# A five-stage graph and attention kernel: semaphores cleared in the next stage, the last value store by SP, the first keys' weights split in the first layer, the adjacency loaded in the second layer

## The chip, the core and the metric

The kernel runs on one core of one Trainium2 chip. The metric is the device time of one execution in microseconds. The time given for a kernel is the median of its runs; the profile is of one further execution with a time of its own.

## What is computed

```python
xn = layernorm(x)                                  # x: 1250 nodes x 1024
# two graph layers, 20000 edges, sorted by destination
h   = relu(xn @ W_self0 + mean_of_neighbours(xn) @ W_neigh0 + b0)
gnn =      h  @ W_self1 + mean_of_neighbours(h)  @ W_neigh1 + b1
# attention with feature maps, 16 heads of 64, 256 features
q, k, v = heads(xn @ w_qkv)
f(z)  = exp(z @ proj - max(z @ proj))
mix   = (f(q) @ (f(k).T @ v)) / (f(q) @ sum(f(k)) + 1e-6)
x = x + gnn + mix @ w_out + b_out
# feed-forward, 8-bit activations, ternary weights, a convolution of 3 taps
x = x + bit_linear(silu(conv(bit_linear(layernorm(x), w1))), w2)
```

Means of neighbours are products with a dense 1250 x 1250 matrix of edge counts, which the kernel builds itself.

## The kernel before

The program is five stages, one function each, and each holds one block with a hand-written queue of instructions for each engine. Nothing is scheduled by a tool: within an engine the order is that of the code, and semaphores order the engines against each other. `stage_nodes` normalizes and turns the nodes, computes V and stores it in DRAM, and builds the count matrix. `stage_sage0` is the first graph layer, `stage_attention` the attention, `stage_sage1` the second layer, `stage_tail` the output projection and the feed-forward part. Products are made exact by splitting each operand in a high and a low part (`_hi` on ScalarE or GpSimd, `_lo` on VectorE) and adding three matmuls, `exact_product`, L141 to L143.

At the end of a stage (L83 to L92, class `Pool`) the block ends in a drain of each engine and a barrier; then `close` has GpSimd clear the stage's semaphores and calls a second barrier. So nothing of the next stage is issued before the clearing is over. What follows are the four seams, numbered in order.

Seam 1. In `stage_nodes` GpSimd issues the thirty stores of V (L315 to L318), two staging buffers in turn. `stage_sage0` begins with products of `W_neigh0`, already split; SP's first loads are the bias and the first two panels of `W_self0` (L796), and ScalarE and VectorE split the first of these before they keep the first product (`keep_p`).

Seam 2. `stage_sage0` walks over eight panels `f` of 128 output features, three column tiles `t` each. For each tile VectorE forms `mean` and `pre` (L946, L951), ScalarE the relu `h_hi` (L883), VectorE `h_lo` (L957), all three `mean` and `pre` pairs ahead of the three `h_lo`, and SP stores both parts once the low one is ready (L833 to L836). In the last panel SP loads the first keys' weights over the buffer of feed-forward weights. `stage_attention` splits them (L1369, L1393), and TensorE waits for that before its first product (L1512).

Seam 3. `stage_attention` takes eight head pairs. In the last one GpSimd, after copying the next layer's weights, waits for TensorE's last projections and issues ten loads of the count matrix from DRAM (five pairs of tiles, 112 and 13 partitions each, 6.25 MB in all), and only then splits the attention output (`split_att`, L1200 to L1205). ScalarE's `keep_out` (L1325 to L1328) waits for an earlier `split_att`, TensorE's last products wait for `keep_out`; each `split_att` waits for the store of the one before. TensorE ends with six of the ten products of `stage_sage1`'s first pass. SP's last act is to wait for all stores.

`stage_sage1` makes four passes `j` of 256 columns. A pass has ten products with the neighbours' weights, then, for each of ten tiles, a product with the self weights (L141 to L143) and twenty matmuls with the count matrix (L1852, L1854). SP loads weights, biases and `x_in` there; GpSimd only adds two biases (L1745). ScalarE splits the self weights after the eighth product (`S_AFTER`), VectorE too (L1788).

Seam 4 leads to `stage_tail`, whose first loads are issued by GpSimd (L1995) and SP.

## Time and profile before

| | |
|---|---|
| Median of 3 runs | 1526.57 us (1525.92 to 1529.47) |
| Profiled execution, its own time | 1526.37 us |
| Its span, first to last instruction | 1523.9 us |
| Mean granted TensorE clock | 0.983 |
| TensorE busy | 1429.2 us, 94% of the span |
| VectorE, ScalarE, GpSimd busy | 741.9, 604.0, 310.6 us |

Seams lie near 161 to 166, 492 to 501, 998 to 1008 and 1316 to 1319 us. A busy TensorE is not one at its peak, since matmuls overlap in their pipeline and its clock is granted at one of two levels; where it idles, the view of waits names the releaser. Queues of engines (PEq, SPq, POOLq, DVEq) stand for their sequencers: drains, semaphore operations and the issue of DMAs.

### The profile page before, as it was taken

The page shows a single profiled execution, that of the slowest core. Times are in us where ns is not written, and L with a number is a line of the kernel's source. Part 1 is how long each engine was busy: PE and PEld are TensorE (multiplying, and loading weights), DVE is VectorE, ACT ScalarE, POOL GpSimd, SP SyncE. Part 2 cuts the span into 40 slices and gives each one's busy share as a digit, 9 for nine tenths or more (in the row PEclk, how much of TensorE's full clock was granted, in tenths as well). Part 3 has the DMA queues.
Part 4 walks back from the last instruction along what each step waited for, and adds up shares of the span by engine and source line. Part 5 has one row for each costly group of instructions (what it writes and reads, how often), then busy time and mean ns, then how long its engine had stood idle before and what let it go on. Part 6 is the DMA issues. An engine that isn't in the chain of part 4 may idle for free. (4 is left out here: it accounts for less than half of the span.)

```text
span 1523.9 us, 25315 instructions
## 1 busy us (share of the span) xinstructions
PE 1429.2 (94%) x9802; PEld 1351.8 (89%) x9802; DVE 741.9 (49%) x1513; ACT 604.0 (40%) x1333; POOL 310.6 (20%) x350
## 2 busy tenths in 40 slices
PE   6999899999999899999999999679999999889986
PEld 5799899999998799999999998669999999767764
DVE  7678133131413365765765765422222313367677
ACT  3388212121322366666666766411111111224434
POOL 2011000000000337447447446310000000000012
PEclk9999999999999899999999999889999999999999
DMA  9231623231412602202202205951211213653313
GB/s 234 44 98 35 203 70 110 70 109 63 137 49 94 160 8 79 65 28 79 65 28 80 65 15 177 282 154 49 64 56 52 67 55 88 172 155 81 104 46 95
DMA packets 138848, 140.39 MB, mean 92 GB/s; under 512 B 41188, under 2 KB 125970, under 8 KB 138364
## 3 DMA queue, kind: packets, MB, share of 16 engines
q1 hardware_dynamic: 133577, 119.80, 26.9%
q0 software_dynamic: 5168, 19.19, 4.6%
q8 instruction: 68, 1.11, 0.3%
q14 instruction: 35, 0.29, 0.1%
HBM read 94.77 MB, written 44.19 MB: 91 GB/s over the span
## 5 line engine op out<-in xcount | busy, mean ns | idle before, releaser
L1282 ACT ACTIVATE att_feat<-att_ps_z,att_neg_max 125x256 f32<-125x256 f32 x320 | 132.0, 479 | 117.2 <-DVE att_neg_max L1404 67.2
L1404 DVE TENSOR_REDUCE att_neg_max<-att_ps_z 125x2 f32<-125x512 f32 x160 | 103.2, 682 | 57.3 <-PE att_ps_z L1527 56.6
L1225 POOL TENSOR_TENSOR att_k_lo<-att_feat,att_k_hi 125x512 fp32r<-125x512 f32 x80 | 107.9, 1370 | 3.2
L141 PE MATMUL sage_ps_p<-graph_wide_hi,turned_hi 128*125 128x256 f32 x320 | 91.2, 285 | 6.2 <-PEq L92 4.8
L1852 PE MATMUL sage_ps_a<-late_p,late_adj 125*125 125x256 f32 x400 | 96.5, 281 | 0.0
L1854 PE MATMUL sage_ps_a<-late_p,late_adj 125*125 125x256 f32 x400 | 96.4, 281 | 0.0
L1766 ACT ACTIVATE sage_mean<-sage_ps_a,all_inv_col 125x256 f32<-125x256 f32 x40 | 19.0, 474 | 182.0 <-PE sage_ps_a L1854 182.0
L142 PE MATMUL sage_ps_p<-graph_wide_lo,turned_hi 128*125 128x256 f32 x320 | 91.0, 284 | 0.0
L141 PE MATMUL sage_ps_s<-late_ws_hi,turned_hi 128*125 128x256 f32 x320 | 89.9, 281 | 1.1 <-DVE late_ws_lo L1788 1.1
L143 PE MATMUL sage_ps_p<-graph_wide_hi,turned_lo 128*125 128x256 f32 x320 | 90.9, 284 | 0.0
L142 PE MATMUL sage_ps_s<-late_ws_lo,turned_hi 128*125 128x256 f32 x320 | 89.8, 281 | 0.0
L143 PE MATMUL sage_ps_s<-late_ws_hi,turned_lo 128*125 128x256 f32 x320 | 89.7, 280 | 0.0
L1808 DVE TENSOR_TENSOR sage_mean<-sage_mean,sage_x_in 125x256 f32<-125x256 f32 x40 | 17.0, 426 | 146.9 <-ACT sage_mean L1766 146.9
L141 PE MATMUL sage_ps_p<-late_wn_hi,turned_hi 128*125 128x256 f32 x272 | 77.3, 284 | 10.1 <-DVEq L1826 10.1
L1028 PE MATMUL sage_ps_n<-graph_adj,sage_p_lo 125*128 125x418 f32 (+1 forms) x240 | 84.5, 352 | 0.0
L1026 PE MATMUL sage_ps_n<-graph_adj,sage_p_hi 125*128 125x418 f32 (+1 forms) x240 | 84.4, 352 | 0.0
L1211 POOL CAST att_v_hi<-att_raw_v 125x1280 fp32r<-125x1280 f32 x8 | 10.1, 1263 | 360.7 <-DMA att_raw_v<-v 350.6
L1512 PE MATMUL att_ps_g<-turned_hi,att_wk_hi 128*128 128x418 f32 (+1 forms) x192 | 71.8, 374 | 8.9 <-DVE att_wk_lo L1393 8.9
L143 PE MATMUL sage_ps_p<-late_wn_hi,turned_lo 128*125 128x256 f32 x272 | 76.9, 283 | 0.0
L142 PE MATMUL sage_ps_p<-late_wn_lo,turned_hi 128*125 128x256 f32 x272 | 76.9, 283 | 0.0
L1852 PEld LDWEIGHTS sage_ps_a<-late_p,late_adj 125*125 125x125 f32 x400 | 74.3, 186 | 0.0
L1854 PEld LDWEIGHTS sage_ps_a<-late_p,late_adj 125*125 125x125 f32 x400 | 74.3, 186 | 0.0
(322 smaller groups left out, 4536.3 us busy)
## 6 DMA issues: line engine op xcount, KB each, us to landing
sage_raw_f<-in_L_ffn_w SPq DMA_DIRECT2D x16, 512.0 KB, 3.9
adj_dram<-graph_adj SPq DMA_DIRECT2D x1, 5468.8 KB
late_adj<-adj_dram POOLq DMA_DIRECT2D x5, 1093.8 KB, 10.1
att_raw_v<-v SPq DMA_DIRECT2D x8, 625.0 KB
oT_hi<-att_att_hi SPq DMA_DIRECT2D x40, 125.0 KB, 1.7
oT_lo<-att_att_lo SPq DMA_DIRECT2D x40, 125.0 KB, 1.9
sage_x_in<-in_x SPq DMA_DIRECT2D x40, 125.0 KB
mid<-sage_mid SPq DMA_DIRECT2D x40, 125.0 KB
```

Source lines behind the costliest of these rows:

```text
L141: pe.matmul(out, lh, rh, start=first, stop=False)
L142: pe.matmul(out, lh, rl, start=False, stop=False)
L143: last = pe.matmul(out, ll, rh, start=False, stop=final)
L1026: pe.matmul(ps_n[t][:, 0:WIDTH[t]], p_hi[0:M, a, at], adj[0:M, a, cols(t)], start=(a == 0), stop=False)
L1028: last = pe.matmul(ps_n[t][:, 0:WIDTH[t]], p_lo[0:M, a, at], adj[0:M, a, cols(t)], start=False, stop=(a == NT - 1))
L1225: nc.gpsimd.tensor_tensor(k_lo[0:M, t % 2, :], feat[0:M, t % 2, :], k_hi[0:M, t % 2, :].bitcast(F32), ALU.subtract).then_inc(k_ready, 1)
L1282: last = nc.scalar.activation(feat[0:M, t % 2, h * NF:(h + 1) * NF], ps_z[t % 2][0:M, h * NF:(h + 1) * NF], ACT.Exp, bias=neg_max[0:M, t % ...
L1404: nc.vector.tensor_reduce(neg_max[0:M, t % 2, :], ps_z[t % 2][0:M, :].rearrange("p (h f) -> p h f", h=2), AX_X, ALU.max, negate=True).then ...
L1512: pe.matmul(out, w_hi[n][:, k, :], xT_hi[:, k, cols(t)], start=(k == 0), stop=False)
L1766: nc.scalar.activation(mean[0:M, t % 2, :], ps_a[t % 2][0:M, 0:PW], ACT.Copy, scale=inv_col[0:M, t:t + 1]).then_inc(mean_ready, 1)
L1852: pe.matmul(ps_a[t % 2][0:M, 0:PW], adj[0:M, t // 2, a, of(t)], p_hi[a], start=(a == 0), stop=False)
L1854: last = pe.matmul(ps_a[t % 2][0:M, 0:PW], adj[0:M, t // 2, a, of(t)], p_lo[a], start=False, stop=(a == NT - 1))
```

## The change

1. `close` is cut in two. A stage's semaphores are now cleared by GpSimd inside the next stage's block (`before.clear()`), and the second barrier is left out between stages.
2. The thirtieth store of V is issued by SP, with a semaphore of its own.
3. The first keys' weights are loaded one panel earlier in `stage_sage0`, into a part of `wide` that is free after the last product with `W_neigh0`, and split there in the last panel, by ScalarE ahead of the feed-forward pieces and by VectorE ahead of the last tiles. Attention's first product reads them there, so some of attention's tiles are placed elsewhere in SBUF.
4. In the last panel of `stage_sage0` VectorE does `h_lo` of a tile right after its `pre`, and SP stores `h_hi` without waiting for `h_lo` (in all panels).
5. The count matrix is loaded by GpSimd at the start of `stage_sage1`, the sum of the biases after the third pair; SP waits for attention's stores there, in the last pass, and GpSimd at the start.

```diff
-        stack.callback(self.close)
+    def clear(self):
+        self.nc.clear_and_free_semaphores(self.sems)
     def close(self):
-        if self.sems:
-            self.nc.clear_and_free_semaphores(self.sems)
-            self.nc.all_engine_barrier()
+        self.clear()
+        self.nc.all_engine_barrier()
...
             sp.wait_ge(src_in, 16)
+            t, at, _ = unit(UNITS - 1)
+            sp.wait_ge(v_kept, UNITS)
+            sp.dma_start(v_dram[tile(t), at], v_kept_at[0:M, (UNITS - 1) % 2, 0:at.stop - at.start]).then_inc(v_last_out, 16)
...
-            for u in range(UNITS):
+            for u in range(UNITS - 1):
                 t, at, _ = unit(u)
                 pool.wait_ge(v_kept, u + 1)
...
-        next_raw = space.over("next_raw", "raw_f", [P, KC, P], F32)
+        next_hi, next_lo, next_raw = (t[:, :, PW:PW + P] for t in wide)
...
-                if f == NF_PAN - 1:
-                    sp.wait_ge(f_seen, 2 * f + 2)
-                    sp.dma_start(next_raw[:, :, :], panel(w_next, 0)).then_inc(next_in, 16)
+                if f == NF_PAN - 2:
+                    sp.wait_ge(p_done, NCH * NT)
+                    sp.dma_start(next_raw, panel(w_next, 0)).then_inc(next_in, 16)
                 for t in range(CT):
+                    sp.wait_ge(h_hi_ready, f * CT + t + 1)
+                    sp.dma_start(hT_hi_dram[f * P:(f + 1) * P, cols(t)], h_hi[:, t, 0:WIDTH[t]].bitcast(F32)).then_inc(h_out[t], 16)
                     sp.wait_ge(h_ready, f * CT + t + 1)
-                    sp.dma_start(hT_hi_dram[f * P:(f + 1) * P, cols(t)], h_hi[:, t, 0:WIDTH[t]].bitcast(F32)).then_inc(h_out[t], 16)
                     sp.dma_start(hT_lo_dram[f * P:(f + 1) * P, cols(t)], h_lo[:, t, 0:WIDTH[t]].bitcast(F32)).then_inc(h_out[t], 16)
...
+        @block.gpsimd
+        def _(pool):
+            before.clear()
...
+                if f == NF_PAN - 1:
+                    act.wait_ge(next_in, 16)
+                    nc.scalar.copy(next_hi, next_raw).then_inc(next_hi_ready, 1)
                 ffn_piece(2 * f)
...
+                if f == NF_PAN - 1:
+                    dve.wait_ge(next_hi_ready, 1)
+                    nc.vector.tensor_tensor(next_lo, next_raw, next_hi.bitcast(F32), ALU.subtract)
+                    for t in range(CT):
+                        before_relu(f, t)
+                        low_part(f, t)
+                else:
+                    for t in range(CT):
+                        before_relu(f, t)
+                    for t in range(CT):
+                        low_part(f, t)
...
-            sp.wait_ge(att_out, 32 * HP * STEPS + 32)
...
             pool.sem_inc(att_out, 32)
+            before.clear()
             pool.wait_ge(blank, 2)
             split_v(0)
...
-                    pool.wait_ge(z_done, HP * 2 * NT)
-                    pool.wait_ge(kv_added, HP * NT + 2)
-                    pool.wait_ge(g_done["q"], HP * CT)
-                    for i in range(PAIRS):
-                        spread_dma(pool, adj[:, i, :, :].bitcast(F32), adj_dram[:, :, 2 * i * M:2 * (i + 1) * M], adj_in[i])
                 for s in (0, 1):
                     split_att(hp, s)
...
-            for n, there, what in (("k", k_first_in, k_first), ("q", raw_in["q"], raw["q"])):
-                act.wait_ge(there, 16)
-                nc.scalar.copy(w_hi[n][:, :, :], what[:, :, :]).then_inc(w_hi_ready[n], 1)
+            act.wait_ge(raw_in["q"], 16)
+            nc.scalar.copy(w_hi["q"][:, :, :], raw["q"][:, :, :]).then_inc(w_hi_ready["q"], 1)
...
-            for n in "kq":
-                split_w(n, 0)
+            dve.sem_inc(w_hi_ready["k"], 1)
+            split_w("q", 0)
...
+                hi, lo = k_first if start_up else (w_hi[n], w_lo[n])
...
-            pe.wait_ge(blank, 2)
+            pe.sem_inc(w_ready["k"], 1)
             gemm("k", 0, 0, CT * KC, start_up=True)
...
+        BIAS_AFTER = 3
...
                 if last:
+                    sp.wait_ge(att_out, 32 * HP * STEPS + 32)
                     sp.wait_ge(w_ready["n"], NPAN)
...
-            pool.wait_ge(bias_in, 32)
-            nc.gpsimd.tensor_tensor(bias[:, :], bias[:, :], bias2[:, :], ALU.add).then_inc(bias_ready, 1)
+            pool.wait_ge(att_out, 32 * HP * STEPS + 32)
+            for i in range(PAIRS):
+                if i == BIAS_AFTER:
+                    pool.wait_ge(bias_in, 32)
+                    nc.gpsimd.tensor_tensor(bias[:, :], bias[:, :], bias2[:, :], ALU.add).then_inc(bias_ready, 1)
+                spread_dma(pool, adj[:, i, :, :].bitcast(F32), adj_dram[:, :, 2 * i * M:2 * (i + 1) * M], adj_in[i])
+            before.clear()
```

`stage_tail` clears the second layer's semaphores after GpSimd's first loads, and alone still closes with a clearing and a barrier.

## Rows read from the trace of the kernel before

**Rows 1.** Waits of TensorE, whole span: releaser, us in total, times, longest.
```profile
PE sage_ps_p L141 <- DVEq L1826: 10.1, 1, 10.1
...
PE att_ps_o L141 <- ACT att_den L1328: 7.1, 2, 5.4
...
PE att_ps_g L141 <- DVE late_p L1476: 1.6, 1, 1.6
...
PE sage_ps_s L141 <- DVE late_ws_lo L1788: 1.1, 1, 1.1
```

**Rows 2.** Instructions of two lines (barriers): duration min/median/max in ns, first and last start.
```profile
L154 POOLq DRAIN  x1: 4222/4222/4222, 160.4 to 160.4; - x1
...
L154 ACTq DRAIN  x1: 228/228/228, 161.2 to 161.2; - x1
...
L154 PEldq EVENT_SEMAPHORE  x1: 51/51/51, 164.8 to 164.8; - x1
...
L92 PEldq EVENT_SEMAPHORE  x5: 51/51/51, 165.7 to 1523.9; - x5
```

**Rows 3.** Timeline at seam 1: start, us, engine, line; idle before and releaser.
```profile
156.70 0.55 POOL L318 DMA_DIRECT2D v<-nodes_v_st  x1 [3.17 <-ACT nodes_v_st L564]
...
165.82 0.55 PE L141 MATMUL sage_ps_p<-graph_wide_hi,turned_hi 128*125 128x256 f32 x1 [4.78 <-PEq L92]
...
172.92 0.42 DVE L901 TENSOR_TENSOR sage_p_lo<-sage_ps_p,sage_p_hi 125x256 fp32r<-125x256 f32 x1
```

**Rows 4.** Stretches: length, busy PE, PEld, DVE, ACT, POOL (instructions); PEclk, DMA, GB/s.
```profile
165.80:172.00 6.20, 6.18 (x30) 6.20 (x31) 0.22 (x1) 1.30 (x2) 0.00 (x0) 0.52 0.90 254
180.00:190.00 10.00, 10.00 (x87) 10.00 (x86) 1.69 (x4) 1.49 (x4) 0.00 (x0) 1.00 0.83 245
501.00:507.00 6.00, 5.98 (x19) 5.76 (x20) 1.83 (x2) 1.57 (x2) 0.00 (x0) 0.57 0.55 152
970.00:981.00 11.00, 9.24 (x43) 9.02 (x44) 4.60 (x4) 2.48 (x6) 0.45 (x1) 0.52 1.03 243
1007.90:1012.00 4.10, 4.09 (x21) 4.09 (x22) 0.00 (x0) 0.00 (x0) 0.00 (x0) 0.58 0.94 291
```

**Rows 5.** Timeline at seam 2, ScalarE, SP's queue and TensorE.
```profile
493.42 0.55 ACT L883 ACTIVATE sage_h_hi<-sage_pre 128x414 fp32r<-128x414 f32 x1 [3.21 <-DVE sage_pre L951]
...
496.25 0.46 SPq L836 DMA_DIRECT2D hT_lo<-sage_h_lo  x1
...
501.02 0.69 PE L1512 MATMUL att_ps_g<-turned_hi,att_wk_hi 128*128 128x418 f32 x1 [8.95 <-DVE att_wk_lo L1393]
```

**Rows 6.** Timeline, end of attention and seam 3, four engines.
```profile
960.14 0.94 POOL L117 DMA_DIRECT2D late_adj<-adj_dram  x1 [15.27 <-PE att_ps_z L1527]
...
968.42 0.36 ACT L1325 COPY att_num<-att_ps_o 64x250 f32<-64x250 f32 x1 [4.57 <-POOL att_att L1200]
...
998.27 0.42 DVE L1476 TENSOR_TENSOR late_p<-att_ps_g,late_p 125x256 fp32r<-125x256 f32 x1 [2.40 <-ACT late_p L1377]
...
1007.91 0.58 PE L141 MATMUL sage_ps_p<-late_wn_hi,turned_hi 128*125 128x256 f32 x1 [10.07 <-DVEq L1826]
```

**Rows 7.** DMA by queue (packets, MB, share), 974 to 980 us, then 1007 to 1018.
```profile
q0 software_dynamic: 289, 1.25, 88.1%
q1 hardware_dynamic: 241, 0.23, 14.2%
...
q1 hardware_dynamic: 2240, 3.02, 90.3%
```

**Rows 8.** Timeline, splits of weights of 128x2048 elements on VectorE and ScalarE.
```profile
953.62 2.28 DVE L1471 TENSOR_TENSOR late_wn_lo<-later_next_raw,late_wn_hi 128x2048 fp32r<-128x2048 f32 x1
...
1015.69 1.92 ACT L1751 CAST late_ws_hi<-late_raw_s 128x2048 fp32r<-128x2048 f32 x1
...
1017.63 4.42 DVE L1788 TENSOR_TENSOR late_ws_lo<-late_raw_s,late_ws_hi 128x2048 fp32r<-128x2048 f32 x1 [1.39 <-ACT late_ws_hi L1751]
```

**Rows 9.** Costliest groups, one of them: busy us, mean ns of one, idle before.
```profile
L1225 POOL TENSOR_TENSOR att_k_lo<-att_feat,att_k_hi 125x512 fp32r<-125x512 f32 x80 | 107.9, 1370 | 3.2
```

More of the change, by code:

```diff
@@ L776, in stage_sage0 @@
         next_in = m.sem("next_in")
+        next_hi_ready = m.sem("next_hi_ready")
         f_in = m.sem("f_in")
@@ L1084, in stage_attention @@
         m.take(h_out)
-        m.take([k_first_in])
-        adj_in = [m.sem(f"adj_in{i}") for i in range(PAIRS)]
         raw_in = {n: m.sem(f"raw_{n}_in") for n in "qkvp"}
@@ L1154, in _ @@
             load_p(0)
-            for i in range(2):
-                sp.wait_ge(v_out[i], 16 * 3 * NT // 2)
+            for i, stores in enumerate((3 * NT // 2, 3 * NT // 2 - 1, 1)):
+                sp.wait_ge(v_out[i], 16 * stores)
             load_v(0)
@@ L1511, in gemm @@
                     out = ps_g[bank][:, 0:WIDTH[t]]
-                    pe.matmul(out, w_hi[n][:, k, :], xT_hi[:, k, cols(t)], start=(k == 0), stop=False)
-                    pe.matmul(out, w_hi[n][:, k, :], xT_lo[:, k, cols(t)], start=False, stop=False)
-                    last = pe.matmul(out, w_lo[n][:, k, :], xT_hi[:, k, cols(t)], start=False, stop=(k == KC - 1))
+                    pe.matmul(out, hi[:, k, :], xT_hi[:, k, cols(t)], start=(k == 0), stop=False)
+                    pe.matmul(out, hi[:, k, :], xT_lo[:, k, cols(t)], start=False, stop=False)
+                    last = pe.matmul(out, lo[:, k, :], xT_hi[:, k, cols(t)], start=False, stop=(k == KC - 1))
                     if k == KC - 1:
@@ L1657, in stage_sage1 @@
         ps_s = [m.bank(f"ps_s{i}") for i in range(2)]
-        m.take(adj_in)
+        m.take([att_out])
+        adj_in = [m.sem(f"adj_in{i}") for i in range(PAIRS)]
         raw_in = {n: m.sem(f"raw_{n}_in") for n in "ns"}
@@ L1872, in whose, with stage_tail @@
     return next(g for g, (a, b) in enumerate(GROUPS_T) if a <= min(u + 1, LAST_T) < b)
-def stage_tail(nc, codes, between, rest, w_out, mid_dram, oT_hi_dram, oT_lo_dram, conv_w, conv_b, w1T_dram, w2T_dram, out,
+def stage_tail(nc, codes, between, rest, before, w_out, mid_dram, oT_hi_dram, oT_lo_dram, conv_w, conv_b, w1T_dram, w2T_dram, out,
                ident, ident_b, unit_w, w_parts, out_raw2, o, mid_out):
@@ L2001, in _ @@
                 pool.dma_start(cb[:, :], conv_b.rearrange("(c p) -> p c", p=P)).then_inc(c_in, 16)
+            before.clear()
             for u in range(ALONE):
@@ L2489, in program @@
     att = Space(nc, "att", later.at)
-    adj_in = stage_attention(nc, att, w_qkv, proj, xT_hi, xT_lo, ident, v_dram, oT_hi, oT_lo,
-                    hT_hi, hT_lo, next_raw, W_neigh1, w1_hi["n"], w1_lo["n"], p_parts, v_out, h_out, k_first_in, k_first,
-                    adj1, adj_dram)
+    attention, att_out = stage_attention(nc, att, sage0, w_qkv, proj, xT_hi, xT_lo, ident, v_dram, oT_hi, oT_lo,
+                    hT_hi, hT_lo, next_raw, W_neigh1, w1_hi["n"], w1_lo["n"], p_parts, v_out, h_out, k_first)
+    assert graph.place["wide_hi"] >= att.place["att_lo"] and att.place["kT_1"] >= graph.place["wide_lo"] + 4 * (KC * 2 * PW - P)
     assert att.place["wq_lo"] == late.place["adj"] and att.at <= p_at + 8 * PW * (NT - FILL)
```

95 lines of the change are left out of this document (48 added, 47 removed).

## The prediction, made blind

> **What bounds the kernel now.** I read the waits of TensorE first. It is busy most of the span, and what it loses lies at the seams between stages: 10.1 us before the first product of the second graph layer, 7.1 us in two waits for ScalarE's `att_den` at the end of attention, 1.6 us for `late_p`, 1.1 us for `late_ws_lo` [rows 1]. A stage ends with every engine draining and a barrier; then GpSimd clears the semaphores and a second barrier follows. TensorE passes the first at 164.8 and the second at 165.7 us, so clearing costs 0.9 us at a seam [rows 2]. The chain of waits at each seam says what ends last there [rows 3, 5, 6], and the table by stretches adds what idling leaves behind: the granted clock was 0.52 of full from 165.8 to 172 us, 0.57 from 501 to 507, 0.52 from 970 to 981, 0.58 from 1007.9 to 1012, each just after TensorE had stopped, and 1.00 once it ran on [rows 4]. Those are stretches at 1.2 instead of 2.4 GHz; they cost 3.0, 2.6, 4.4 (0.48 of 9.24 us busy) and 1.7 us of work.
>
> **Seam 1, value projection to first layer.** GpSimd's drain took 4.22 us after its last store of V, while ScalarE's was over at 161.4 [rows 2]. With that store on SP, GpSimd's last one is the one at 156.70 [rows 3], and the same drain ends by 161. SP's queue is empty there; the store waits for the same copy and costs it half a microsecond. ScalarE then ends last: release at about 161.55 for 164.8, less 0.9 for clearing; TensorE starts at 161.7 instead of 165.82 [rows 3]: **-4.1**. It stopped at 161.04 (165.82 less 4.78), so it idles 0.7 us and I expect the clock to hold: **-3.0**. What is late next: the third product needs bank 0 back, and the split that frees it stands behind the split of the first self weights, whose load is issued at the stage's start. That split ended at 173.34, 7.6 us after the release [rows 3]; shifted it ends at 169.2. At full clock a product of 24 matmuls takes 2.8 us (87 matmuls in 10 us [rows 4]), so TensorE is there at 167.4: **+1.8**. Sum **-5.3**, between -4.1 (clock falls, no new wait) and -7.1.
>
> **Seam 2, first layer to attention.** TensorE stops at 492.07 (501.02 less 8.95 [rows 5]). It waits for stores, two barriers, and the split of the first keys' weights on ScalarE and VectorE. The change does that split inside the last feature panel, where the copy and the subtraction (estimates, half of the 1.92 and 2.28 us that twice the size takes [rows 8]) stand ahead of work that waits for TensorE anyway; uncovered they would cost 2.1 us. The last relu ends at 493.97 [rows 5]; its low part takes about as long as the relu, 0.6, its store is issued at 494.6 and is off SP at 495.1, for 496.71 now (496.25 plus 0.46 [rows 5]). I allow 0.8 us for SP's branch, the barrier and the start, so TensorE begins near 495.9 instead of 501.02: **-5.1**. It idles 3.8 us, still long enough for the clock to fall in some of the places above; I take 1.7 us lost where 2.6 are lost now: **-0.9** (0 to -2.6). GpSimd clears the first layer's semaphores at attention's start, about 1 us, while it would only wait for V. Sum **-6.0**, between -4.0 and -7.7.
>
> **End of attention and seam 3.** GpSimd issues ten adjacency loads from 960.14 on, ahead of its `split_att` work [rows 6]. Three things hang on that. ScalarE's `keep_out` waits 4.57 us for `att_att` until 968.42 [rows 6]; without the loads it goes on at about 963.9, and TensorE's 5.4 us wait [rows 1] becomes 0.7: **-4.7**. The idle that halved the clock until 981 goes, and the stores of the attention output no longer land late, so `late_p` is not waited for: **-4.4** and **-1.6**. And the stage need not wait for GpSimd's last splits and stores: TensorE stops at 997.84 and restarts at 1007.91 [rows 6]; in the changed kernel VectorE's last split (ended at 998.69, 0.85 us later [rows 6]) ends last, so I take 0.85, 0.1 for the barrier and 0.85 until the first product: 1.8 us idle, **-8.3**, and the clock holds at the start of the second layer, **-1.7**. These make -20.7.
>
> **What the moved loads cost.** The same 6.25 MB now start with the second layer, beside SP's loads of the first self weights (1,024 rows of 1 KB), two biases and more. In 6 us with both queues at work, GpSimd's queue moved 289 packets and 1.25 MB, SP's 241 packets and 0.23 MB [rows 7]; alone, SP's queue moved 2,240 packets in 11 us, 204 a microsecond [rows 7]. So a packet of one alternates with a packet of the other, and SP's small ones lose. GpSimd issues three pairs (3.75 MB) before it waits for the bias: 18 us at that rate. SP's weights get 723 packets in that time and 120 or so before it; the rest follow in 1 us, and they land about 19 us after the release. Then 1.92 us on ScalarE, and 2.28 on VectorE, as `late_wn_lo` took [rows 8]: ready at 23.4. TensorE has done its four products 0.85 + 11.3 = 12.2 us after the release: it waits 11.2 instead of 1.1, **+10.1**, and idles long enough to halve the clock again, **+2**. Bounds: 0, if SP's load is over before the other begins, and +17 if the alternation lasts until its last packet (1,024 at 241 in 6 us: 25 us), which it would with all five pairs issued. I take the alternation, which a row shows. Queued behind the wait are, on ScalarE and VectorE, the splits of the last two products; the stores and loads of the first output tiles come behind two more megabytes of weights on SP, which could cost 8 us more if the adjacency is still under way then. The adjacency itself is needed after one more product and is there. The page "DMA: Bandwidth & Descriptors" of the Trainium skill says in its section "Queues, rings and completion order" that an engine serves its queues in turn, a whole packet of typically 9 to 17 descriptors each time. If SP's turn were that long, its 64 rows an engine would need a few turns only, and the sum would be that of the first rival.
>
> One price changes for the better: the bias sum moves behind the third pair. Now it runs on GpSimd beside `late_ws_lo`, which takes 4.42 us there and 2.28 for the same shape elsewhere [rows 8]. The Trainium skill, "GPSIMD Engine Reference", Specifications, says that the two engines share an SBUF interface, with contention for VectorE instructions with two SBUF inputs. The trace agrees by 2.1 us; if the bias sum still met the split, that much would come on top.
>
> **Seam 4, second layer to tail.** Only the clearing goes: **-0.9** (0 to -0.9), since the first loads of the tail start that much earlier.
>
> **Sum.** -5.3 - 6.0 - 20.7 + 12.1 - 0.9 = -20.8 us. The profiled execution took 1526.37 us (span 1523.9), within 0.2 of the median 1526.57 of the runs shown. Forecast: 1526.4 - 20.8 = **1505.5 us**.
>
> **Rivals.**
> *The loads don't disturb each other:* the weights are in before GpSimd's packets start to flow. For it: SP issues first, and GpSimd's descriptors may take microseconds to begin. Against it: the alternation in the row. It gives 1505.5 - 12.1 = 1493.4; chance 0.22.
> *The contention bites twice:* after the weights, the first tiles' stores and `x_in` loads also queue behind weights in 1-KB packets while pairs four and five flow; 8 us more, 1514; or the bounds above. Chance 0.15.
> *A seam does not shrink:* the barrier stays where it was, since a drain or a store that I can't see ends as late as the one removed. Seams 1 to 4 without their -4.1, -5.1 and -8.3 would give 1523, within the measurement's reach. For it: a wait is put down to one releaser only. Against it: the drains listed one by one [rows 2]. Chance 0.04.
> *Slower:* attention's tiles are placed elsewhere in SBUF. If GpSimd's `att_k_lo`, 80 of them at 1.37 us [rows 9], on which the key half of each head pair hangs, ran slower at the new place, each 0.26 us more would eat 21 us; from 0.32 us each on, the kernel is over 0.3% slower, around 1535. Nothing in the trace says that a place matters, only instructions that run beside each other. Chance 0.03.
>
> **How the numbers follow.** Forecast 0.56, rivals 0.22, 0.15, 0.04 and 0.03. 0.3% (4.6 us) is about what a measurement of this kernel can tell from no change. Faster by more: 0.56 + 0.22 + 0.15 = 0.93; within: 0.04; slower: 0.03. The range takes in the first rival with its clock terms (1492) and the double contention (1515).
>
> **What would show it.** Seam 1: TensorE's first product of the first layer under 1 us after its last of the stage before, at clock 1.00, and a wait of about 2 us for `sage_p_lo` before the third product. Seam 2: start about 4 us after the stop, with no wait for `att_wk_lo`. Attention's end: waits for `att_den` of 0.7 and 1.6 us, no wait for `late_p`, clock 1.00. Second layer: start 1.8 us after the stop; a wait of about 11 us for `late_ws_lo`, and SP's load of `late_raw_s` landing near 19 us after the release. If that wait is near 1 us and no other grows, the first rival holds. Wrong altogether would be: a clock that falls although TensorE barely idles, a new wait in the last panel of the first layer, or longer instructions in attention.

## The result, and the profile after

| | Kernel before | Changed kernel |
|---|---|---|
| Time, median of five runs each | 1526.57 us (1523.84 to 1529.47) | 1513.63 us (1511.30 to 1517.85) |
| Ratio, 95% interval | | 0.9917 [0.9894, 0.9940] |
| Profiled execution, its own time | 1526.37 us | 1517.85 us |
| Span of it | 1523.9 us | 1516.0 us |

The change is worth 12.9 us by the medians. The profiled execution of the changed kernel is the slowest of its five runs: its first stage, which the change does not touch until its last store, ended 3.5 us later than in the profile of before (TensorE stops at 165.22 less 0.72 = 164.50 us, for 161.04). Mostly for that reason the two spans differ by only 7.9 us.

TensorE's waits in the changed kernel, the longest and those at the places of the change (engine, tile and line, what is waited for: us in total, times, longest):

```profile
PE sage_ps_s L144 <- DVE sage_mid L1841: 12.6, 2, 8.3
PE nodes_ps_w L706 <- DVE nodes_part L411: 7.1, 1, 7.1
...
PE att_ps_g L1532 <- PEq L1642: 4.2, 1, 4.2
...
PE tail_ps_x L144 <- PEq L1668: 2.4, 1, 2.4
PE att_ps_o L144 <- ACT att_den L1350: 2.4, 2, 1.7
PE sage_ps_p L144 <- DVE sage_p_lo L917: 2.0, 1, 2.0
...
PE sage_ps_p L144 <- DVEq L1854: 1.6, 1, 1.6
...
PE sage_ps_a L1880 <- DMA late_adj<-adj_dram: 1.5, 1, 1.5
```

Where [rows 1] had 10.1 us at the second layer's start there are 1.6, where it had 7.1 for `att_den` there are 2.4, and `late_p` and `late_ws_lo` are not waited for at all. In their place stand 12.6 us for `sage_mid`, in the second layer's first output tiles. The seams themselves, from the timeline (start, duration, what, and in brackets the engine's idle time before it and what released it):

```profile
163.67 0.30 SPq L301 DMA_DIRECT2D v<-nodes_v_st  x1
...
165.22 0.36 PE L144 MATMUL sage_ps_p<-graph_wide_hi,turned_hi 128*125 128x256 f32 x1 [0.72 <-PEq L157]
...
173.12 0.38 PE L144 MATMUL sage_ps_p<-graph_wide_hi,turned_hi 128*125 128x256 f32 x1 [2.00 <-DVE sage_p_lo L917]
...
496.84 0.72 PE L1532 MATMUL att_ps_g<-turned_hi,graph_wide_hi 128*128 128x418 f32 x1 [4.18 <-PEq L1642]
...
984.90 0.38 PE L144 MATMUL sage_ps_p<-late_wn_hi,turned_hi 128*125 128x256 f32 x1 [1.62 <-DVEq L1854]
```

They answer to [rows 3, 5, 6]: 0.72 us idle for 4.78, 4.18 for 8.95, 1.62 for 10.07. The granted clock in the stretches that matter (length, busy us and instructions of PE, PEld, DVE, ACT, POOL, then PEclk, DMA share, GB/s), as in [rows 4]:

```profile
174.40:177.80 3.40, 3.40 (x18) 3.40 (x17) 0.00 (x0) 0.18 (x1) 0.00 (x0) 0.50 0.92 372
496.84:502.00 5.16, 5.16 (x15) 4.92 (x16) 0.45 (x1) 1.39 (x2) 0.00 (x0) 0.50 0.73 185
959.40:966.30 6.90, 5.21 (x25) 4.95 (x25) 4.60 (x4) 2.05 (x6) 3.94 (x7) 0.51 0.12 41
970.00:981.00 11.00, 11.00 (x96) 11.00 (x94) 2.94 (x5) 2.39 (x7) 2.41 (x4) 1.00 0.14 47
984.90:1016.00 31.10, 27.70 (x228) 27.17 (x228) 5.17 (x8) 4.83 (x8) 9.84 (x11) 1.00 1.01 245
1017.50:1024.30 6.80, 5.86 (x27) 5.86 (x28) 0.85 (x2) 0.00 (x0) 0.00 (x0) 0.50 1.04 218
1031.10:1037.90 6.80, 3.07 (x14) 3.07 (x15) 2.55 (x6) 0.00 (x0) 0.00 (x0) 0.50 0.30 96
```

The clock holds over the third seam, as forecast, but it is at 1.2 GHz in shorter stretches after the waits for `sage_p_lo`, at seam 2, before the end of attention, and twice in the second layer's first tiles. The DMA engines are full (share 1.01 on average) from 984.9 to 1016 us.

The second layer's start, in the changed kernel's timeline:

```profile
984.51 0.38 SPq L1711 DMA_DIRECT2D late_raw_s<-in_L_gnn_W_self  x1
...
991.68 1.91 ACT L1779 CAST late_ws_hi<-late_raw_s 128x2048 fp32r<-128x2048 f32 x1 [0.41 <-DMA late_raw_s<-in_L_gnn_W_self]
993.62 2.29 DVE L1816 TENSOR_TENSOR late_ws_lo<-late_raw_s,late_ws_hi 128x2048 fp32r<-128x2048 f32 x1 [1.90 <-ACT late_ws_hi L1779]
...
1008.78 14.09 SPq L1753 DMA_DIRECT2D mid<-sage_mid  x1
...
1017.05 0.43 DVE L1832 TENSOR_TENSOR sage_x_in<-sage_x_in,sage_bias 125x256 f32<-125x256 f32 x1 [8.44 <-DMA sage_x_in<-in_x]
1033.44 0.42 DVE L1832 TENSOR_TENSOR sage_x_in<-sage_x_in,sage_bias 125x256 f32<-125x256 f32 x1 [15.05 <-DMA sage_x_in<-in_x]
...
1034.83 0.58 PE L144 MATMUL sage_ps_s<-late_ws_hi,turned_hi 128*125 128x256 f32 x1 [8.31 <-DVE sage_mid L1841]
...
1068.84 0.42 DVE L1841 TENSOR_TENSOR sage_mid<-sage_ps_s,sage_mean 125x256 f32<-125x256 f32 x1
```

The self weights land 7.2 us after their issue, and ScalarE waits 0.41 us for them. `late_ws_lo` takes 2.29 us for the 4.42 of [rows 8], since the bias sum now runs elsewhere. Then VectorE waits 8.4 and 15.1 us for `x_in`, a load of 125 KB, and SP needs 14.09 us to issue one store of `mid`. The last row is the tenth and last `mid` of the first pass; the tiles just before it already follow each other every 5.2 us, here and in the kernel before, where the tenth `mid` is this one:

```profile
1075.52 0.43 DVE L1813 TENSOR_TENSOR sage_mid<-sage_ps_s,sage_mean 125x256 f32<-125x256 f32 x1
```

From TensorE's first product of the stage to the tenth `mid` are 83.9 us (1068.84 less 984.90), and 67.6 (1075.52 less 1007.91) before. When `late_ws_lo` is ready the changed kernel is 26.1 us ahead (993.62 plus 2.29, for 1017.63 plus 4.42 in [rows 8]), at the tenth `mid` 6.7. The next section counts in these terms.

### The profile page after: what moved, and what is told of

The parts are those of the page before. It is cut to its first block and busy times, and to the rows that moved or that the text cites. A ratio compares the mean times of both kernels' runs of the same rounds, so it can differ in the third digit from the quotient of the medians.

```text
span 1516.0 us, 25279 instructions
## 1 busy us (share of the span) xinstructions
PE 1431.3 (94%) x9800; PEld 1352.8 (89%) x9802; DVE 742.0 (49%) x1513; ACT 604.6 (40%) x1333; POOL 310.1 (20%) x349
## 5 line engine op out<-in xcount | busy, mean ns | idle before, releaser
L1251 POOL TENSOR_TENSOR att_k_lo<-att_feat,att_k_hi 125x512 fp32r<-125x512 f32 x80 | 107.9, 1370 | 3.2
L144 PE MATMUL sage_ps_s<-late_ws_hi,turned_hi 128*125 128x256 f32 x320 | 92.0, 287 | 12.6 <-DVE sage_mid L1841 12.6
L1237 POOL CAST att_v_hi<-att_raw_v 125x1280 fp32r<-125x1280 f32 x8 | 10.1, 1262 | 358.0 <-DMA att_raw_v<-v 348.6
L144 PEld LDWEIGHTS sage_ps_s<-late_ws_hi,turned_hi 128*125 128x125 f32 x320 | 61.1, 191 | 13.2 <-DVE sage_mid L1841 13.2
```

The source lines that it names most:

```text
L144: pe.matmul(out, lh, rh, start=first, stop=False)
L1251: nc.gpsimd.tensor_tensor(k_lo[0:M, t % 2, :], feat[0:M, t % 2, :], k_hi[0:M, t % 2, :].bitcast(F32), ALU.subtract).then_inc(k_ready, 1)
```

## All kernels in one table

Each kernel below was profiled once. From its trace come TensorE's first instruction of each stage with the idle time before it, and the tenth `mid` of the second layer, as in the rows above; the columns are differences of these times. "First layer" runs from the end of the V products to TensorE's last instruction of the first layer, so it has seam 1 in it; "rest" from the tenth `mid` to the span's end. All in us.

| Kernel | V products end | First layer | Seam 2 | Attention | Seam 3 | Ten tiles | Rest | Median | Ratio [95%] |
|---|---|---|---|---|---|---|---|---|---|
| before | 161.0 | 331.0 | 8.95 | 496.8 | 10.07 | 67.6 | 448.4 | 1526.57 | 1 |
| changed | 164.5 | 328.2 | 4.18 | 486.4 | 1.62 | 83.9 | 447.2 | 1513.63 | 0.9917 [0.9894, 0.9940] |
| seams_only | 162.7 | 326.5 | 7.62 | 495.2 | 8.81 | 68.1 | 445.3 | 1515.77 | 0.9918 [0.9898, 0.9939] |
| v_store_back | 161.7 | 329.9 | 4.21 | 483.6 | 1.61 | 84.0 | 447.3 | 1513.90 | 0.9910 [0.9889, 0.9931] |
| keys_back | 161.2 | 326.7 | 5.85 | 484.1 | 1.61 | 85.7 | 448.9 | 1516.55 | 0.9920 [0.9899, 0.9941] |
| keep_first | 162.7 | 324.3 | 4.18 | 483.7 | 1.62 | 85.9 | 448.2 | 1511.51 | 0.9877 [0.9851, 0.9902] |
| weights_later | 161.5 | 328.1 | 4.18 | 482.8 | 1.62 | 76.0 | 447.4 | 1504.51 | 0.9845 [0.9823, 0.9868] |
| one_pair | 164.1 | 326.3 | 4.18 | 483.5 | 1.61 | 76.3 | 447.7 | 1505.64 | 0.9856 [0.9834, 0.9879] |
| bias_first | 164.3 | 326.4 | 4.18 | 485.2 | 1.61 | 90.2 | 445.1 | 1519.22 | 0.9952 [0.9935, 0.9969] |
| paced | 161.2 | 326.4 | 4.18 | 482.8 | 1.62 | 73.0 | 447.3 | 1498.24 | 0.9814 [0.9794, 0.9835] |
| paced_all | 161.1 | 324.3 | 4.18 | 487.9 | 1.61 | 77.4 | 448.7 | 1501.48 | 0.9827 [0.9803, 0.9850] |
| paced_keep | 163.7 | 324.3 | 4.21 | 485.4 | 1.61 | 72.3 | 448.7 | 1498.77 | 0.9825 [0.9808, 0.9843] |
| paced2_keep | 161.2 | 324.4 | 4.21 | 483.3 | 1.61 | 72.9 | 447.2 | 1495.65 | 0.9795 [0.9782, 0.9808] |

What repeats from kernel to kernel with the same code in a stage is a cost; what does not is the scatter of one execution: 3.5 us in the first column, 5.1 in attention (482.8 to 487.9, where the clock falls near its end in some runs and not in others), 3.8 in the rest. Each ratio is to runs of the kernel before on the same chip.

## Experiments on the parts of the change

**seams_only.** The kernel before, with the clearing in the next stage and the last store of V by SP, and nothing else:

```diff
+    def clear(self):
+        self.nc.clear_and_free_semaphores(self.sems)
...
-            for u in range(UNITS):
+            for u in range(UNITS - 1):
```

> The kernel before, with two of the four parts of the change: semaphores cleared by GpSimd in the next stage, and the last store of V by SP. The adjacency is loaded in attention and the first keys' weights are split at attention's start, as before. By my terms: seam 1 between -2.9 (what the changed kernel's trace shows at the end of the first layer) and -5.3, the other three seams -0.9 each: 1518.5 to 1521 us where 1526.6 was, and the other two parts bring the remaining 5 to 7 us of the change's 12.9. Rival 1, the seams bring nearly all of it and the moved loads give back what they win: 1514 to 1516. Rival 2, clearing on GpSimd beside the first loads costs what the barrier saved: 1524 to 1527.

Its waits of TensorE:

```profile
PE sage_ps_p L143 <- DVEq L1838: 8.8, 1, 8.8
PE att_ps_g L1523 <- DVE att_wk_lo L1404: 7.6, 1, 7.6
PE att_ps_o L143 <- ACT att_den L1339: 7.1, 2, 5.4
```

The attention end is as before (7.1 us for `att_den`), seams 2 and 3 are 1.3 us shorter each, the first layer 4.6. The ratio, 0.9918, is that of the whole change. The forecast of 1518.5 to 1521 us missed, and rival 1 of this run holds, at its upper edge: within the intervals, which are 3 to 4 us wide to each side, the two small parts bring as much as the whole change, and the moved loads give back what they win. The steps that this trace shows come to about 8 us (4.6, 1.3, 1.3 and 0.8 at seam 4, where the idle time is 2.36 us for 3.12); the 3.0 us less in "rest" and the 1.6 in attention are within the scatter named above, but for the 0.8, so of the ratio's 12.5 us some 4 have no step to their name.

**keys_back.** The changed kernel with the split of the keys' weights at attention's start:

```diff
+            act.wait_ge(k_first_in, 16)
+            nc.scalar.copy(k_first[0], k_raw).then_inc(w_hi_ready["k"], 1)
...
-            pe.sem_inc(w_ready["k"], 1)
+            pe.wait_ge(w_ready["k"], 1)
```

> The changed kernel, with the split of the first keys' weights back at the start of attention (their load stays in the first layer's seventh panel). From two traces: TensorE idles 4.2 us at seam 2 in the changed kernel and 7.6 in the kernel with the seams alone, so the split should cost 3.4 us on the path: 1517 us. Rival: 1 us of those 3.4 came from the order of the last stores, which stays changed here: idle 6.3 (4.2 plus a copy and a subtraction of 2.1 us together), 1515.7. Second rival: the copy and the subtraction in the last panel cost TensorE nothing there and the panel gets no shorter without them; if it did, by up to 2.1 us, the two would cancel and the time would be 1513.6.

```profile
493.72 0.69 PE L1531 MATMUL att_ps_g<-turned_hi,graph_wide_hi 128*128 128x418 f32 x1 [5.85 <-DVE graph_wide_lo L1502]
```

The median, 1516.55, lies between the 1517 of the theory and the 1515.7 of its rival and cannot choose; the trace can. Idle 5.85 instead of 4.18 us: 1.7 for the split (the first rival had 2.1), and the first layer does not get shorter without it (326.7, for 326.3 to 326.4 in the three kernels that keep the split there and hold the clock). The other 1.8 of the 3.4 us between 7.62 and 4.18 lie in what else the change does in the last panel, the order of low parts and stores and the earlier load; these were not run apart. Set beside seams_only this kernel also prices the moved adjacency and the new order of stores together: attention 11.1 us and seam 3 7.2 us shorter, the ten tiles 17.6 longer, the ratios 0.9920 and 0.9918.

**v_store_back.** The last store of V on GpSimd's queue again:

```diff
-            sp.wait_ge(v_kept, UNITS)
-            sp.dma_start(v_dram[tile(t), at], ...).then_inc(v_last_out, 16)
...
-            for u in range(UNITS - 1):
+            for u in range(UNITS):
```

> The changed kernel, with the last store of V back on GpSimd's queue. Theory: GpSimd's drain of 4.2 us after that store then ends last again; TensorE idles about 4 us at seam 1 instead of 0.72 (+3.3), the wait for sage_p_lo (2.0) goes because the products come later, and the clock falls at the seam instead of at 174: net +1.5 to +3.3, 1515 to 1517 us. Rival: the clearing alone made the seam short, and the store only added to SP's queue: 1513 or less, idle under 2 us.

```profile
165.61 0.55 PE L144 MATMUL sage_ps_p<-graph_wide_hi,turned_hi 128*125 128x256 f32 x1 [3.95 <-PEq L157]
```

The idle time is the 4 us that GpSimd's drain predicts, and the first layer takes 329.9 us for 328.2 or 326.4. In the trace, then, the store is worth 1.7 to 3.5 us; the time missed its forecast of 1515 to 1517, and the medians (1513.9 and 1513.6) cannot tell the gain from nothing. The mechanism is shown, the gain only in the trace.

**keep_first.** The wait for `sage_p_lo` taken away by splitting the self weights behind two products, on ScalarE and VectorE alike:

```diff
-            split_ws(0)
             for f in range(NF_PAN):
                 if f % 2 == 0:
                     for n in range(f // 2 * NT, (f // 2 + 1) * NT):
                         keep_p(n)
+                        if n == 1:
+                            split_ws(0)
```

> The changed kernel, but ScalarE and VectorE split the first self weights of the first layer behind the first two products of the stage instead of ahead of them. Theory: TensorE's clock fell at 174.4 us because of its 2.0 us wait for sage_p_lo at 173.1, and not because of the 0.72 us at the seam. Then the wait goes (-2.0), the clock stays at full speed there (-1.7), and the kernel takes about 1510 us (3.7 less than 1513.6). Rival: the clock falls because of the 0.72 us at the seam or of the stage before, then only 2.0 us go, 1511.6, and the granted clock shows about 0.5 somewhere from 165 to 180. Second rival: the self weights become late for their own product ten products later, 1513 or more with a wait for the self weights' low part.

The wait goes and the first layer takes 324.3 us, in all four kernels with this edit. Of the 3.8 us less than in the changed kernel's profile, 2.1 are the wait. The other 1.7 are the clock, and they are not tied to the wait as I had it: five of the seven kernels that have the wait (seams_only, keys_back, one_pair, bias_first, paced) held 2.4 GHz through it and took 326.3 to 326.7 us, two (the changed kernel and weights_later) did not and took 328.1 and 328.2. Two of the seven waits, one in a kernel that held and one in a kernel that did not:

```profile
169.88 0.38 PE L144 MATMUL sage_ps_p<-graph_wide_hi,turned_hi 128*125 128x256 f32 x1 [2.09 <-DVE sage_p_lo L913]
...
170.03 0.38 PE L144 MATMUL sage_ps_p<-graph_wide_hi,turned_hi 128*125 128x256 f32 x1 [1.96 <-DVE sage_p_lo L917]
```

The first is keys_back, where the granted clock stayed at 1.00; the second is weights_later, where it was 0.58 from 170 to 172 us. The five waits that it survived were 1.73 to 2.09 us long, the two that it did not 1.96 and 2.00. So after a wait of about 2 us here the clock falls sometimes, and the length of the wait alone does not decide it. By the medians the edit cannot be told from nothing: the intervals of 0.9877 and 0.9917 overlap.

## Experiments on the second layer

**weights_later.** In the first pass SP issues the next two weight panels behind tiles 2 and 5 instead of ahead of tile 0:

```diff
+        N_AT, S_AT = 2, 5
...
-                else:
+                elif not first:
                     load_next(j)
                 for t in range(NT):
+                    if first and t in (N_AT, S_AT):
+                        n = "n" if t == N_AT else "s"
+                        sp.wait_ge(w_ready[n], 1)
+                        load_w(n, 1)
```

> The changed kernel, but in the first of the four column passes of the second layer SP issues the two next weight panels (1 MB each) behind the third and the sixth output tile's store instead of ahead of the first. Theory: in the changed kernel the first stores of mid and loads of x_in queue on SP's ring behind these 2 MB, whose 1-KB packets alternate with the adjacency's; VectorE waits 8.4 and 15.1 us for x_in, SP's store of mid takes 14.09 us to issue, TensorE waits 12.6 us for sage_mid and its clock halves twice. Then nearly all of that goes: SP's first store of mid issues in under 2 us, TensorE's wait for sage_mid falls below 2 us, and the kernel takes 1496 to 1501 us (13 to 17 less than 1513.6). Rival 1, the adjacency's own packets fill the 16 DMA engines, whatever stands in SP's queue: x_in and mid still alternate with them, the waits shrink by a third and the time is 1508 to 1510. Rival 2, the loss comes from the adjacency's late landing (1.5 us) and the clock that falls after it: no change, 1513.

```profile
1002.88 0.44 SPq L1720 DMA_DIRECT2D sage_x_in<-in_x  x1
...
1011.66 0.42 DVE L1838 TENSOR_TENSOR sage_x_in<-sage_x_in,sage_bias 125x256 f32<-125x256 f32 x1 [9.13 <-DMA sage_x_in<-in_x]
```

The store of `mid` ahead of this load is issued in 0.28 us again, so the 14.09 us were SP's own full queue. But a load of 125 KB that has only that store, as small as itself, ahead of it in the queue still takes 8.3 us to land (from the end of its issue at 1003.32) beside the adjacency. Ten tiles take 76.0 us: 7.9 of the excess of 16.3 are gone, 8.4 are left. The median, 1504.5, lies outside both ranges, 1496 to 1501 and 1508 to 1510: my theory and its first rival had half of it each. The traffic from 1002.5 to 1011.7 us shows what the small load meets:

```profile
q0 software_dynamic: 430, 1.92, 95.8%
q1 hardware_dynamic: 122, 0.12, 6.8%
```

Here the two queues (q1 is SP's, q0 GpSimd's; packets, MB, share of the 16 DMA engines) do not move packets one for one, as they will be seen to do further on where SP has whole weight panels in its queue: SP's moves 122 while GpSimd's moves 430. When nothing else is under way, in the kernel before from 1050 to 1052.9 us, the same store and load keep the 16 engines busy for only 23% of the time. Both would follow if a load of 125 rows used only a few of the 16 engines; no run isolates that.

**one_pair.** Only the last adjacency pair is loaded, and every tile uses it, so the aggregation of this layer is not the reference's:

```diff
             for i in range(PAIRS):
+                if i < PAIRS - 1:
+                    continue
```

> The changed kernel with four of the five adjacency loads left out; every output tile of the second layer is summed with the last pair's columns, so the aggregation of that layer is not the reference's. It prices the contention by itself: 5 MB less in the first 40 us. Theory: without them nothing in SP's queue is late; first ten tiles 67.5 to 69 us instead of 83.9, 1497 to 1499 us. Rival: SP's own 4.25 MB ahead of the third x_in cost something in any case, 72 to 76 us, 1502 to 1506; then it is the weights' place in the queue and not the adjacency that should be changed.

```profile
1002.82 0.55 PE L1882 MATMUL sage_ps_a<-late_p,late_adj 125*125 125x256 f32 x1 [8.56 <-DMA late_adj<-adj_dram]
```

The edit has a side effect: the last pair is issued behind the bias sum, at 993.3 us, so TensorE waits 8.56 us for it, and the time, 1505.6, falls in the rival's range by this accident and not by the rival's cause. Less that wait the ten tiles take 67.8 us (76.34 less 8.56), as in the kernel before, and not one `x_in` is waited for, although SP's queue holds the same 4.25 MB. The wait gave SP's queue 8.56 us more time, so this run alone does not clear it. Two others do: the kernel before and seams_only have the same loads in SP's queue at this place and no adjacency, and their ten tiles take 67.6 and 68.1 us, with no `x_in` waited for. SP's loads alone cost nothing; it is both together.

**bias_first.** Does the order inside SP's queue decide who meets the adjacency? The two bias loads go ahead of the self weights:

```diff
-            load_w("s", 0)
             for v, to in ((b_graph, bias), (b_out, bias2)):
                 sp.dma_start(to[:, :], ...).then_inc(bias_in, 16)
+            load_w("s", 0)
```

> The changed kernel, but SP issues the two bias loads (1 MB in 1-KB packets) ahead of the first self weights of the second layer instead of behind them. Theory: in the changed kernel these weights escape the alternation because SP's queue moves 1,130 packets in the 6 us after its issue, and GpSimd's first packet comes 5.2 us after its own; from then on both move about 40 a microsecond. Moved behind 1,024 other packets, the weights fall into the alternation: late_raw_s lands 27 to 32 us after the stage's start instead of 7.1, TensorE waits 20 to 28 us for late_ws_lo, and since the waits for sage_mid (12.6) shrink meanwhile, the kernel takes 1522 to 1532 us. Rival: SP's queue wins the engines anyway because its loads were issued first; late_raw_s lands within 14 us, a wait of 6 us at most, 1513 to 1518.

```profile
late_raw_s<-in_L_gnn_W_self SPq DMA_DIRECT2D x1, 1024.0 KB, 29.8
```

```profile
PE sage_ps_s L144 <- DVE late_ws_lo L1816: 22.9, 1, 22.9
```

The weights now land after 29.8 us, and TensorE waits 22.9 us for their low part: both inside what the theory said. (The time, 1519.2, is 3 us under its range: the waits for `sage_mid` vanish altogether.) One thing in the expectation is wrong: the bias loads are 1 MB, but not in 1-KB packets. From 982.1 to 986.0 us SP's queue moves this:

```profile
q1 hardware_dynamic: 287, 0.99, 93.3%
```

That is 287 packets for 0.99 MB, most of them of 4 KB, so the two biases are some 256 packets and the weights stand behind these, not behind 1,024. When GpSimd's first packets move, 4.8 us after their issue, SP's queue has moved 416 packets in that time, so most of the weights are still to come. This is the kind of wait that the prediction had put into the changed kernel, twice as long. The page of DMA traffic shows why it was not there; the changed kernel in 984.9 to 990.0, 990.0 to 992.0 and 1000 to 1010 us (queue, kind: packets, MB, share of the 16 engines):

```profile
DMA packets 1097, 1.37 MB, mean 269 GB/s; under 512 B 15, under 2 KB 1016, under 8 KB 1095
q1 hardware_dynamic: 1095, 1.35, 83.0%
...
q1 hardware_dynamic: 107, 0.31, 52.5%
q0 software_dynamic: 59, 0.29, 47.6%
...
q0 software_dynamic: 443, 2.00, 82.7%
q1 hardware_dynamic: 441, 0.45, 21.4%
```

GpSimd issues its first load at 984.95 and none of its packets moves until 990.0, over 5 us later; by then 1,095 of SP's are through, and the weights were 1,024 of them. In the other kernels the first of these loads begins about 4.2 to 5 us after its issue, and in one_pair about 2.0 us, although SP's queue moved 727 packets in those 2 us; what sets this delay stays open. From 1000 to 1010 the two queues move 441 and 443: one for one, 44 a microsecond, 0.045 MB a microsecond for SP and 0.2 for GpSimd. The page "DMA: Bandwidth & Descriptors" of the Trainium skill puts the first byte of a transfer issued by GpSimd at about 1 us, in its section "Latency and other measured facts". This trace disagrees, with more than 5 us for a load of 1.09 MB. How long a turn of one queue is, these counts do not tell: turns of many rows each, on both sides, would give the same counts and the same 29.8 us.

**paced.** GpSimd spaces its pairs by what TensorE has summed:

```diff
             for i in range(PAIRS):
-                if i == BIAS_AFTER:
+                if i >= 2:
+                    pool.wait_ge(agg_done, 2 * i - 3)
+                if i == 1:
                     pool.wait_ge(bias_in, 32)
+                    pool.wait_ge(w_ready["s"], 1)
                     nc.gpsimd.tensor_tensor(bias[:, :], ...
```

> The changed kernel, but GpSimd spaces the five adjacency pairs: pair 0 at once, the bias sum behind VectorE's split of the self weights, then pair 1, and pairs 2, 3, 4 once TensorE has summed 1, 3 and 5 output tiles. SP's queue is as in the changed kernel. Theory (SP's small packets lose to the adjacency's large ones, one for one, while both are there): 4.25 MB of SP's queue and pairs 0 and 1 (2.5 MB) stand ahead of the third x_in, at about 0.27 MB a microsecond 25 us after the stage's start, where it is needed at 22 to 25. The stage's first ten tiles, 83.9 us from TensorE's start to the tenth mid (67.6 in the kernel before), take 68 to 72 us; kernel 1500 to 1503 us. Rival 1, the weights in SP's own queue alone make x_in late: 76 us or more, 1506 to 1508. Rival 2, the later pairs land too late: waits for late_adj of 3 us and more at tiles 4, 6 and 8, 1508 and up.

```profile
q1 hardware_dynamic: 1911, 1.96, 102.9%
q0 software_dynamic: 51, 0.11, 7.1%
```

That is 988 to 996 us: the gap behind pair 0 lets SP's queue move 239 packets a microsecond, and the two panels pass in it. Ten tiles take 73.0 us and no `sage_mid` is waited for; the kernel takes 1498.2 us, 15.4 less than the changed one by the medians, and 1.9% less than the kernel before. What is left over 67.6 is 2.8 us for `late_ws_lo` (1.1 before), 1.9 for the adjacency's next pair, stretches at the lower clock (0.83 granted from 990 to 1000, 0.72 from 1006 to 1012) and an `x_in` that still takes 14 us.

**paced_all.** Spacing, later weights and keep_first together:

> Three edits on the changed kernel together: the spaced adjacency, the two next weight panels behind the third and sixth tile's store, and in the first layer the split of the first self weights behind the first two products. If the three act on separate costs they add: first ten tiles of the second layer 68 to 70 us instead of 83.9 (-14 to -16), the first layer 3.8 us shorter as in its own run: 1494 to 1497 us. If spacing and the later weights win the same 8 us twice: 1499 to 1501. If the pairs come late: waits for late_adj, 1503 and up.

```profile
1014.36 2.44 SPq L1722 DMA_DIRECT2D sage_x_in<-in_x  x1
...
1030.48 0.43 DVE L1843 TENSOR_TENSOR sage_x_in<-sage_x_in,sage_bias 125x256 f32<-125x256 f32 x1 [10.57 <-DMA sage_x_in<-in_x]
```

They do not add; together they are worse than spacing alone in the trace (ten tiles 77.4 for 73.0), and no better by the medians (1501.5 for 1498.2, with overlapping intervals). Put later, the next panel starts at 1004.6 us, just when pairs 1 and 2 are under way, and the `x_in` loads issued at 1014.36 and 1020.26 queue behind it. The one issued at 998.94, ahead of the panel, lands late as well, after 13 us, so the panel is not the only cause. The gap that spacing had made for the weights was left empty. The time lies just above the second case, 1499 to 1501; none of the three had this cause.

**paced_keep and paced2_keep.** Spacing and keep_first, in two spacings. In the second, pair 1 goes ahead of the bias sum and pairs 2 to 4 wait for one tile more:

```diff
+                if i == 1:
+                    pool.wait_ge(w_ready["s"], 1)
+                if i == 2:
+                    pool.wait_ge(bias_in, 32)
+                    nc.gpsimd.tensor_tensor(bias[:, :], ...
+                if i >= 2:
+                    pool.wait_ge(agg_done, 2 * i - 2)
```

> Two edits on the changed kernel: the spaced adjacency (1498.2 us by itself, 15.4 less than 1513.6) and, in the first layer, the first self weights split behind two products (1511.5 by itself, -3.8 in its trace). They lie in different stages: if they add, 1494 to 1497 us. If the clock falls elsewhere in the first layer instead, as it did once in that place without any wait having changed, 1498.

> As the run with the spaced adjacency and the later split, but pair 1 is issued ahead of the bias sum, right behind VectorE's split of the self weights, and pairs 2, 3, 4 a tile later (once 2, 4 and 6 tiles are summed). In the first version the third x_in took 14 us to land, because the next self weights and pairs 1 and 2 were under way together. Theory: fewer bytes at that moment, the third mid comes 5.2 us behind the second instead of 10.8, first ten tiles 68 to 70 us instead of 73.0, 1491 to 1494 us. Rival: a pair takes 13 to 14 us to land, so pairs 2 to 4 come late, waits for late_adj of 1 to 4 us, 1495 to 1500.

```profile
PE sage_ps_s L144 <- DVE sage_mid L1847: 4.1, 1, 4.1
PE sage_ps_a L1886 <- DMA late_adj<-adj_dram: 1.9, 1, 1.9
```

Both have the first layer at 324.3 or 324.4 us, so in the traces that gain adds. The first missed its forecast of 1494 to 1497 (1498.8), and by the median it is no faster than paced: its one profile lies 3.8 us behind paced at the end, and its late first stage (163.7 for 161.2) and longer attention (485.4 for 482.8) make up 5.1. The second is the best kernel of the study, 1495.65 us, ratio 0.9795 [0.9782, 0.9808], and beats both the kernel before and the changed one; against paced alone (0.9814) the intervals overlap. Its theory, 1491 to 1494 us, missed, and its rival's time and cause came (1495 to 1500, a pair late by 1 to 4 us). Its ten tiles still take 72.9 us, not the 68 to 70 expected: with pairs 1 and 2 elsewhere, TensorE waits 4.1 us for a `mid` whose `x_in` is late all the same, and 1.9 for a pair.

## Why the prediction was right or wrong, step by step

The time, 1513.6, lies in the range (1492 to 1515), 8.1 us above the forecast of 1505.5 (the sum as printed gives 1505.6) and on the second rival's 1514. That it lies in the range is in part luck: the costliest new wait of the forecast did not come, and another, the second half of the rival that it had given 0.15, took its place and was larger. By the steps, each from the profiles:

- **Seam 1**, -5.3 forecast. The release came as worked out (idle 0.72 us for 0.7) and so did the wait for `sage_p_lo` (2.00 us for 1.8). The step that failed is "I expect the clock to hold: -3.0": it held at the seam but fell after that wait. The first layer with its seam got 2.9 us shorter in this profile, 4.6 where the clock held (table).
- **Seam 2**, -6.0 forecast, -4.8 measured in idle time. The start 4 us behind the stop was right (4.18). The clock term, -0.9, did not come: TensorE ran at 0.50 for 5.2 us from 496.84 on, and in every other kernel the granted clock was 0.50 to 0.76 in the first 6 us of attention.
- **End of attention**, -10.7 forecast, attention 10.4 us shorter, but not by the forecast's terms alone. The `att_den` waits are 0.66 and 1.7 us (2.4 in all) and `late_p` is not waited for, as forecast. The clock fell all the same, from 959.4 to 966.3 us, where 13.7 us had been slow before; in v_store_back, with the same code here, it held. About 2 us of the gain lie in the head pairs ahead of that, which no term had.
- **Seam 3**, -8.3 forecast, -8.45 measured, with the clock at 1.00 behind it. All of this went as worked out.
- **The moved loads**, +12.1 forecast. The ten tiles took 16.3 us more; since the 1.7 us of clock at their start were won, the loads cost 18.0. The step that failed is that the self weights land 19 us after the release, because "SP's weights get 723 packets in that time and 120 or so before it": 1,095 packets went before, GpSimd's first came over 5 us after its issue, and the wait of 11.2 us was 0. Behind them the loss appears as the second rival's second half: `sage_mid` 12.6 us, the adjacency's first pair 1.5 (the text had it "is there"), and 5.86 and 3.07 us of work at half speed, 4.5 us. Less the 1.1 of `late_ws_lo` that went, these make 17.5 of the 18.0 (12.6 + 1.5 + 4.5 - 1.1). The price of "8 us more" for that part was half of what it was. Without bias_first the 1:1 rate would be no more than a plausible story; with the weights moved behind the megabyte of biases a wait of the forecast kind came, 22.9 us long. One thing the prediction concluded beside this does not follow: long turns of SP's queue would not by themselves give the first rival's time, since with turns of as many rows on GpSimd's side the weights would meet the same bytes.
- **The bias sum's clash** went as forecast: 2.29 us for 4.42.
- **Seam 4**, -0.9 forecast, -0.75 measured (idle 2.37 us for 3.12).
- The **fourth rival** (slower `att_k_lo` at another place in SBUF) is false: 80 of them take 1,370 ns each, as in [rows 9].

The idle times at the seams came in sign and size by their mechanisms; the clock behind them did not always. The forecast's figure was off by three terms of the same kind, clock terms that I booked as if a fall had one cause (part of the 3.0, the 0.9, and part of the one in attention), and by the contention, put at the wrong loads and 5.9 us too low. The first stage of this execution, 3.5 us late, is scatter and no error of a step.

Left open: what the clock's fall depends on after a wait of 2 us; what sets the delay of GpSimd's first packets, 2.0 to over 5 us; why a load of 125 rows is slow beside the adjacency even with little ahead of it; and some 4 us of seams_only's gain. And v_store_back's time: only its trace separates it from the changed kernel.

## What to carry to other kernels

When a large load is moved next to small ones, list the other queue's loads in their order with their bytes and mark which of them stand in front of the moment at which the large packets start to flow. Here those were safe, the weight panels behind them ran at the ratio of the packet sizes, and a load of 125 KB took 8 to 15 us. Space the large load by the consumer's progress and leave the queue's own bulk where the gap is: here that was worth 15 us, more than the change itself, while delaying the bulk into the next burst undid 4 of the 11 us won in the ten tiles. And before crediting a large part of a change, run the small parts alone: here clearing semaphores in the next stage and moving one store brought as much as the whole, within 3 to 4 us.

## What the runs showed of the hardware that I had not expected

- The packets of the first adjacency load began over 5 us after GpSimd issued it (none from 984.95 to 990.0); later the two queues moved packet for packet, 443 to 441 in 10 us, while the bytes differed by more than four times (2.00 and 0.45 MB).
- That one for one did not hold for a store and a load of 125 rows: beside 430 packets of the adjacency SP's queue moved 122 in 9.2 us (weights_later).
- A full queue held the issuing engine: one store of 125 KB took 14.09 us to issue on SP, 0.28 where the 2 MB ahead of it were issued later (weights_later), and 0.32 where they were there but four of the five adjacency pairs were not (one_pair).
- A wait of TensorE of 1.7 to 2.1 us at the same place brought the clock down in two kernels (1.96 and 2.00 us) and left it at 2.4 GHz in five (1.73 to 2.09), for 1.7 us of difference.
